# Two causal attentions: q and k in two float32r parts instead of three bf16 parts, each head's score products in half of the array's rows

## The edit

q and k are split into two float32r parts (a high one and the rest), and three products of parts are kept. A head then needs 48 rows of stack, or 50 with the two rows of its maxima, and both passes put even heads into rows 0 to 63 of the array and odd heads into rows 64 to 127. The projection writes each part once (no third part, no buffer of the rest), a stack takes 6 copies per head instead of 12 with elements twice as wide, and the maxima are split in 2 VectorE operations instead of 5 and copied in 6 DMAs instead of 3. The second set of q stacks takes over the memory of the parts of group 0. The order of the steps and slots is still made by the same plan.

```diff
@@ -53,21 +53,17 @@
 GH = 4
 NG = H // GH
 VW = D + 1
-PARTS = 3
-Q_PART = [0, 0, 1, 0, 1, 2]
-K_PART = [0, 1, 0, 2, 1, 0]
+PARTS = 2
+Q_PART = [0, 1, 0]
+K_PART = [0, 0, 1]
 NS = len(Q_PART)
 STACK_DMAS = 2 * NS
 
 
 
-
-FIRST_PRODUCTS = 3
 HALF = P // 2
-SLOT_ROWS = [[(s // FIRST_PRODUCTS + odd) % 2 * HALF + s % FIRST_PRODUCTS * D for s in range(NS)] for odd in range(2)]
-MAX_ROW = P - PARTS
-BETWEEN = [(FIRST_PRODUCTS * D, HALF), (HALF + FIRST_PRODUCTS * D, P)]
-FIRST_ROWS = [slice(0, HALF), slice(HALF, MAX_ROW)]
+PRODUCT_ROWS = NS * D
+SCORE_ROWS = PRODUCT_ROWS + PARTS
 LAT = 64
 
 
...
@@ -131,13 +127,12 @@
 
 
     TURN_LAG, LEAD, OUTPUT_LAG, LOADED_AFTER = 1, 3, 4, 2
-    STEP_COST, BURST, LOAD_LENGTH = 300, 6500, 160
+    STEP_COST, BURST, LOAD_LENGTH = 300, 6500, 320
 
     def __init__(self, tile0):
         chunks = [(c, max(0, tile0 - TPC * c)) for c in range(NCH) if TPC * (c + 1) > tile0]
         self.per_group, self.first_chunk = len(chunks), chunks[0][0]
 
-        self.whole_items = len(chunks) if tile0 else 0
         self.items = [(g, c, first) for g in range(NG) for c, first in (chunks if g % 2 == 0 else reversed(chunks))]
         self.steps = [(n, g, c, kt) for n, (g, c, _) in enumerate(self.items) for kt in range(TPC * (c + 1))]
         self.diagonal = [s for s, (n, g, c, kt) in enumerate(self.steps) if kt - TPC * c >= self.items[n][2]]
...
@@ -353,8 +348,8 @@
         wo = sb("wo", [P, KT, C])
         with ExitStack() as inner:
             sb = scratch(k, inner)
-            parts, values = sb("parts", [P, NG, PARTS, T], BF16), sb("values", [P, NT, H, VW])
-            stacks = sb("stack_q0", [P, NCH, GH, CH], BF16), sb("stack_k0", [P, NCH, GH, CH], BF16)
+            parts, values = sb("parts", [P, NG, PARTS, T], F32R), sb("values", [P, NT, H, VW])
+            stacks = sb("stack_q0", [P, NCH, GH // 2, CH], F32R), sb("stack_k0", [P, GH // 2, T], F32R)
             project(k, layer, xT, parts, values, stacks)
             attend(k, ATTENTION[layer], parts, values, o, stacks, wo, k["a"]["L0_attn_Wo" if layer == 0 else "L1_attn_Wc"])
         if layer:
...
@@ -604,18 +590,14 @@
                     if what == "split":
                         m = u
                         dve.wait_ge(S["high"], m + 1)
-                        if m >= 2:
-                            dve.wait_ge(S["low"], m - 1)
-                            dve.wait_ge(S["mid"], m - 1)
-                        high = parts[:, m // NCH, 0, (m % NCH) * CH:(m % NCH + 1) * CH]
+                        high = parts[:, m // NCH, 0, (m % NCH) * CH:(m % NCH + 1) * CH].bitcast(F32)
+                        low = parts[:, m // NCH, 1, (m % NCH) * CH:(m % NCH + 1) * CH]
                         if rot:
                             dve.wait_ge(S["v"], m + 1)
-                            dve.tensor_tensor(rbuf[:, m % 2, :], vbuf[:, m % 3, :], high, ALU.subtract)\
-                                .then_inc(S["rest"], 1)
+                            dve.tensor_tensor(low, vbuf[:, m % 3, :], high, ALU.subtract).then_inc(S["low"], 1)
                         else:
-                            dve.scalar_tensor_tensor(out=rbuf[:, m % 2, :], in0=ps[:, place["qk", m] % 8, :],
-                                                     scalar=qscale[:, 0:1], in1=high, op0=ALU.mult, op1=ALU.subtract)\
-                                .then_inc(S["rest"], 1)
+                            dve.scalar_tensor_tensor(out=low, in0=ps[:, place["qk", m] % 8, :], scalar=qscale[:, 0:1],
+                                                     in1=high, op0=ALU.mult, op1=ALU.subtract).then_inc(S["low"], 1)
 
             @block.gpsimd
             def _(pool):
...
+                            pool.wait_ge(S["low"], u - 2)
                         pool.tensor_tensor(vbuf[:, u % 3, :], prod[:, u % 2, 0, :], prod[:, u % 2, 1, :], ALU.add)\
                             .then_inc(S["v"], 1)
-                    if what == "split":
-                        m = u
-                        pool.wait_ge(S["rest"], m + 1)
-                        pool.wait_ge(S["mid"], m + 1)
-                        cols = slice((m % NCH) * CH, (m % NCH + 1) * CH)
-                        pool.tensor_tensor(parts[:, m // NCH, 2, cols], rbuf[:, m % 2, :], parts[:, m // NCH, 1, cols],
-                                           ALU.subtract).then_inc(S["low"], 1)
     S.end()
 
 
...
     SCORE, SCORE_BANKS, PV, FIRST_PASS = 0, 3, 3, 4
     PROBS, PV_LAG = 3, 2
     with ExitStack() as ctx:
         sb = scratch(k, ctx)
-        stacks = [stacks, (sb("stack_q", [P, NCH, GH, CH], BF16), sb("stack_k", [P, NCH, GH, CH], BF16))]
+        free = parts[:, 0, :, :].rearrange("p s n -> p (s n)").rearrange("p (c h n) -> p c h n", c=NCH, h=GH // 2)
+        stacks = [stacks, (free, sb("stack_k", [P, GH // 2, T], F32R))]
         probs = sb("probs", [P, PROBS, GH, CH])
         osb = sb("o_dims", [P, CH])
         wide_mask, unread = sb("wide_mask", [P, CH], BF16), sb("masked_scores", [P, 2, CH])
-        chunk_max = sb("chunk_max", [P, 2, GH, TPC, NCH])
+        chunk_max = sb("chunk_max", [P, 2, 2, GH // 2, TPC, NCH])
         neg_max = sb("neg_max", [P, 2, GH * TPC])
-        mT = sb("max_rows_f", [GH * TPC, 2, P])
-        mrow = sb("max_rows", [GH * TPC, 2, PARTS, P], BF16)
+        mrow = sb("max_rows", [GH * TPC, 2, PARTS, P], F32R)
         rden = sb("rden", [P, TPC * GH])
 
         with nc.Block() as block:
             @block.sync
             def _(sp):
                 sp.dma_start(wo[:, :, :], wo_in.rearrange("(t p) n -> p t n", p=P)).then_inc(S["w_in"], 16)
-                for r0, r1 in BETWEEN:
-                    for i in range(2):
-                        own = slice(r0, r1 if i else min(r1, MAX_ROW))
-                        c0 = 0 if i else plan.first_chunk
-                        sp.dma_start(stacks[1][i][own, c0:, :, :], stacks[0][i][own, c0:, :, :]).then_inc(S["between"], 16)
+                for half in (0, HALF):
+                    own = slice(half + PRODUCT_ROWS, half + SCORE_ROWS)
+                    sp.dma_start(stacks[1][1][own, :, :].bitcast(F32), stacks[0][1][own, :, :].bitcast(F32))\
+                        .then_inc(S["ones_in"], 16)
                 def rows_after(s):
 
                     for m in plan.steps_slots(s):
                         n, what = plan.slots[m]
                         if what == "maxima":
                             g, c, first = plan.items[n]
-                            sp.wait_ge(S["max_split"], 4 * (n + 1))
-                            for i in range(PARTS):
-                                sp.dma_start(stacks[g % 2][0][MAX_ROW + i:MAX_ROW + i + 1, c, :, :],
-                                             mrow[:, n % 2, i, :]).then_inc(S[f"rows{n}"], 16)
+                            sp.wait_ge(S["max_split"], n + 1)
+                            sp.wait_ge(S["bank_read"], plan.place[n, "maxima"] + 1)
+                            for odd in range(2):
+                                for i in range(PARTS):
+                                    row = odd * HALF + PRODUCT_ROWS + i
+                                    own = slice(odd * GH // 2 * TPC, (odd + 1) * GH // 2 * TPC)
+                                    sp.dma_start(stacks[g % 2][0][row:row + 1, c, :, :].bitcast(F32),
+                                                 mrow[own, n % 2, i, :].bitcast(F32)).then_inc(S[f"rows{n}"], 16)
 
                 rows_after(-1)
                 for s, (n, g, c, kt) in enumerate(plan.steps):
@@ -753,9 +731,11 @@
                     masked = j0 == "all"
                     for j in heads:
                         at = (j // 2) * width if masked else 0
-                        rows = slice(0, MAX_ROW) if n < plan.whole_items else FIRST_ROWS[j % 2]
-                        ins = pe.matmul(banks[j % 2][:, at:at + width], sq[rows, c, j, i * P:(i + 1) * P],
-                                        sk[rows, cc, j, 0:width], start=True, stop=not masked, skip_group_check=True)
+                        rows = slice(j % 2 * HALF, j % 2 * HALF + PRODUCT_ROWS)
+                        ins = pe.matmul(banks[j % 2][:, at:at + width],
+                                        sq[rows, c, j // 2, i * P:(i + 1) * P],
+                                        sk[rows, j // 2, cc * CH:cc * CH + width], start=True, stop=not masked,
+                                        skip_group_check=True)
                         if masked and j % 2:
                             for odd in range(2):
                                 ins = pe.matmul(banks[odd][:, at + width - P:at + width], identb[:, :],
...
@@ -787,9 +767,9 @@
                     slots = plan.steps_slots(s)
                     at = [(len(slots) * i + 2) // 3 for i in range(4)]
                     if kt == 0:
-                        pe.wait_ge(S[f"rows{n}"], 16 * PARTS)
+                        pe.wait_ge(S[f"rows{n}"], 16 * 2 * PARTS)
                         if g:
-                            pe.wait_ge(S["between"], 16 * 4)
```

(77 more changed lines are left out.)

## The computation

```python
def _L0_attn_ref(x, Wq, Wk, Wv, Wo):
    h, d = (16, 16)
    scale = d ** (-0.25)
    q = (x @ Wq).reshape(b, t, h, d) * scale
    k = (x @ Wk).reshape(b, t, h, d) * scale
    v = (x @ Wv).reshape(b, t, h, d)
    dot = jnp.einsum('bqhd,bkhd->bhqk', q, k)
    dot = jnp.where(causal[None, None], dot, -jnp.inf)
    attn = jax.nn.softmax(dot, axis=-1)
    out = jnp.einsum('bhqk,bkhd->bqhd', attn, v).reshape(b, t, h * d)
    return out @ Wo
...
x = _layernorm(x + _L0_attn_ref(x, L0_attn_Wq, L0_attn_Wk, L0_attn_Wv, L0_attn_Wo), axis=-1)
x = _layernorm(x + _L0_ffn_ref(x, L0_ffn_weight, L0_ffn_bias, L0_ffn_delta_w, L0_ffn_delta_act), axis=-1)
x = _layernorm(x + _L1_attn_ref(x, L1_attn_Wq_down, ...), axis=-1)
x = _layernorm(x + _L1_ffn_ref(x, L1_ffn_wqkv, ...), axis=-1)
```

## Where the time went without the edit

| | |
|---|---|
| time, median of 3 runs | 1316.68 us (1315.23 to 1318.43) |
| the profiled execution, span of its slowest core (core 4) | 1321.8 us |
| TensorE matmul busy | 1148.2 us (87%), weight loads 486.2 us (37%) |
| VectorE busy | 882.6 us (67%) |
| ScalarE busy | 737.0 us (56%) |
| GpSimd busy | 252.4 us (19%) |
| L830 exp, ScalarE, x1088 | 496.5 us busy; 254.9 us idle before it, 219.6 of them for L800 |
| L876 maxima, VectorE, x320 | 377.0 us busy; 74.7 us idle before it, 73.2 of them for L757 |
| L800 second-pass scores, TensorE, x1025 | 301.6 us busy |
| L777 value product, TensorE, x2176 | 243.2 us busy |
| L757 first-pass scores, TensorE, x992 | 203.8 us busy |

### One profiled run, no edit

How to read it: one execution, slowest core, us unless ns; L and a number is a source line. 1 busy time by engine, 2 the same in 40 slices (tenths; PEclk the granted TensorE clock), 3 DMA queues, 4 the chain that set the end, 5 groups by cost and what they waited for, 6 DMA issues and landing times. The chain is left out here.

```text
span 1321.8 us, 19316 instructions; the slowest of 8 cores (1304.0 to 1321.8 us)
## 1 busy us (share of the span) xinstructions
PE 1148.2 (87%) x6391; PEld 486.2 (37%) x6454; DVE 882.6 (67%) x1751; ACT 737.0 (56%) x1644; POOL 252.4 (19%) x254
## 2 busy tenths in 40 slices
PE   6778999999999998777988897999883799879987
PEld 3512222223222224664442221322232355655556
DVE  4699988888887652995669874988402576236643
ACT  4326677677777785524523666767861366226641
POOL 4300000002000001123830000100013442243311
PEclk9959999999999999977877889989996799989999
DMA  4524003101300001102231203030003200220000
GB/s 110 101 38 83 1 1 67 31 2 33 65 1 2 1 1 65 37 0 64 50 53 33 42 4 70 2 69 6 0 18 107 52 1 13 81 78 10 1 21 20
DMA packets 55741, 47.55 MB, mean 36 GB/s; under 512 B 20364, under 2 KB 51680, under 8 KB 55264
## 3 DMA queue, kind: packets, MB, share of 16 engines
q1 hardware_dynamic: 55642, 46.32, 15.6%
HBM read 20.24 MB, written 0.66 MB: 16 GB/s over the span
## 5 line engine op out<-in xcount | busy, mean ns | idle before, releaser
L830 ACT ACTIVATE probs<-banks 128x512 f32<-128x512 f32 (+3 forms) x1088 | 496.5, 515 | 254.9 <-PE banks L800 219.6
L876 DVE TENSOR_REDUCE chunk_max<-banks 128x2 f32<-128x1024 f32 x320 | 377.0, 1219 | 74.7 <-PE banks L757 73.2
L800 PE MATMUL banks<-stack_q,stack_k 128*128 128x512 bf16 (+3 forms) x1025 | 301.6, 347 | 14.3 <-ACT probs L830 11.9
L777 PE MATMUL banks<-probs,values 128*17 128x512 f32 (+3 forms) x2176 | 243.2, 520 | 2.4 <-ACT probs L830 1.8
L757 PE MATMUL banks<-stack_k,stack_q 64*128 64x512 bf16 (+5 forms) x992 | 203.8, 384 | 46.2 <-DVE chunk_max L876 16.5
L721 POOL TENSOR_SCALAR_AFFINE_SELECT probs<-probs 128x512 f32<-128x512 f32 x88 | 56.0, 637 | 724.4 <-ACT probs L830 724.4
L800 PEld LDWEIGHTS banks<-stack_q,stack_k 128*128 128x128 bf16 x1088 | 87.8, 97 | 280.7 <-ACT probs L830 191.7
L870 DVE CUSTOM_DVE_ANT_0 masked_scores<-banks,wide_mask 128x384 f32<-128x384 f32 x192 | 112.0, 620 | 31.5 <-PE banks L757 25.4
L757 PEld LDWEIGHTS banks<-stack_k,stack_q 64*128 64x128 bf16 (+1 forms) x992 | 49.8, 94 | 201.3 <-issue 85.2
L1477 PE MATMUL banks<-wqkv,hT 128*128 128x512 f32 x132 | 67.7, 658 | 2.6 <-issue 1.6
L1609 ACT ACTIVATE probs_l<-probs_l,nmax 128x256 f32<-128x256 f32 x80 | 40.0, 500 | 52.4 <-DVE nmax L1733 52.2
(11 more groups left out here) (191 smaller groups left out, 1300.0 us busy)
## 6 DMA issues: line engine op xcount, KB each, us to landing
stack_k<-parts SPq DMA_DIRECT2D x192, 64.0 KB, 2.3
stack_q<-parts SPq DMA_DIRECT2D x96, 64.0 KB, 2.3
stack_q<-parts SPq DMA_DIRECT2D x96, 32.0 KB, 2.0
wqkv<-in_L_ffn_wqkv SPq DMA_DIRECT2D x6, 512.0 KB, 19.3
w<-in_L_ffn_w SPq DMA_DIRECT2D x8, 320.0 KB, 3.3
x_tok<-in_L_attn_x SPq DMA_DIRECT2D x4, 512.0 KB, 7.9
rope<-in_c_rope SPq DMA_DIRECT2D x1, 2048.0 KB, 9.2
xpos<-in_c_xpos SPq DMA_DIRECT2D x2, 768.0 KB, 4.9
```

What stands on the lines that cost most here:

```text
L777: ins = pe.matmul(ps[32 * j:32 * j + VW, PV, off:CH], values[:, kt, g * GH + j, :], probs[:, s % PROBS, j, off:CH], start=(kt == 0), stop= ...
L800: pe.matmul(ps[:, SCORE + q % SCORE_BANKS, off:CH], sk[:, kt // TPC, j, (kt % TPC) * P:(kt % TPC + 1) * P], sq[:, c, j, off:CH], start=Tru ...
L830: act.activation(probs[:, s % PROBS, j, off:CH], ps[:, SCORE + q % SCORE_BANKS, off:CH], ACT.Exp)\
L876: dve.tensor_reduce(chunk_max[:, n % 2, j0:j0 + 2, i, cc], banks, AX.X, ALU.max)\
```

## Measured

Change in run time: +7.0%.

The changed kernel takes 1409.28 us (median of 4 runs, 1405.31 to 1412.49) against 1317.56 us of the kernel before in the same runs: 1.070 times as long (95% interval 1.067 to 1.074), about 92 us slower. The prediction was 1284 us and faster.

What follows compares the result with a forecast made beforehand. TensorE was taken to bound the kernel where the change acts. Of about 50 us from pairing heads 1 and 2, 30 were kept, with about 3 from fewer copies, giving 1284 us, range 1258 to 1325.

Steps and rivals of the forecast that it cites:

- a float32r score costs TensorE what a bf16 one does: Score matmuls and weight loads: nothing counted for the type, as nothing in the trace priced it.
- the pairing of heads: Second-pass scores: heads 1 and 2 run together, about 0.25 us a step, about 50 us over 272 steps, 30 kept.
- fewer copies: Ahead of each attention: fewer stack copies save about 3 us together; less split work in the projections counts nothing.
- the clock: Milder form of the slower case: granted clock 1.00 in the attention but 0.81 in the f32 stretch, 600 to 680 us.
- The rival that the prediction named: Float32r matmul or load costs more; at half rate some 0.7 us on a 2.4 us step, about 1450 us; slower 0.18 overall.

## Afterwards

### Why the prediction was wrong

**The main cause is the element type.** The kernel with everything of the change but float32r, its score operands in bf16, takes 1302.9 us: 106 us less than the changed kernel at 1409.3 and 14 less than the kernel before at 1317. The half-array tile didn't cost the 92 us; putting the second pass back over the whole array with float32r kept made the kernel slower still, 1451.5 us.

**That a float32r score costs TensorE what a bf16 one does was the step that failed.** The prediction's sum was 30 us kept from the pairing of heads and 3 from fewer copies. It put the type at nothing, as nothing in the trace priced it, and named it as the risk; it also left the clock at 1.00. The columns stream at the same rate: a second score in the same rows adds 0.23 us. What got longer is the weight load, at full clock 0.18 to 0.19 us against 0.10 (216 and 226 ns on average in the changed kernel, half clock included, against 97). With the second pass over the whole array, where TensorE goes from the second pass to the first or back, the load stands bare, with no matmul of the same kind ahead of it to hide it: a lone score shows 0.50 us instead of 0.39, and 0.43 to 0.44 us pass from one kind to the other instead of 0.32 to 0.33. A step has some four such switches at 0.10 to 0.12 us, and at full clock a step of the first attention is 0.41 us, or 15%, longer than in bf16 (481.8 against 417.6 us for 156 steps). With half tiles, where some loads and matmuls run beside those of the other half, it is 0.20 us, or 8%. The Trainium skill, in "TensorE: Matmul & The Clock Gate", section "Weight-path perf modes — Fast Weight Load (FWL) and DoubleRow", says that the fast weight load is on for 128 weights if the input type is not FP32. The traces agree if float32r counts as FP32 there: at full clock a load of 128 columns took 0.10 us in bf16 and 0.18 to 0.19 in float32r, as in f32 (0.19).

**The half clock was the second half of the cost, and float32r and half tiles bring it together.** The prediction named the clock as a risk, by the 0.81 of a stretch of f32 work; what came was 0.50, the lower level of 1.2 GHz (half clock). The 0.81 wasn't a matter of the type either. In the kernel before, core 0 was granted 0.96 in that stretch, and later, in the bf16 matmuls of the second attention, core 4 stood at 0.81 and core 0 at 1.00 (busy time of PE, PEld, DVE, ACT and POOL, then the clock, DMA share and GB/s; the first two lines are core 0, the last is core 4):

```profile
600.00:680.00 80.00, 65.51 (x201) 35.75 (x199) 48.52 (x86) 37.76 (x68) 51.62 (x35) 0.96 0.22 56
710.00:770.00 60.00, 54.75 (x371) 15.80 (x369) 53.64 (x74) 38.54 (x86) 1.28 (x2) 1.00 0.18 36
710.00:770.00 60.00, 55.32 (x329) 15.26 (x331) 50.90 (x69) 34.83 (x80) 1.27 (x2) 0.81 0.19 38
```

Six of its eight cores had 70 to 75 us of this in the second attention, which took them 276 to 279 us against 273 on the other two; neither the changed kernel nor an experiment had any there. The time at half clock in both attentions, means over the cores, is 63 us in bf16 on the whole array, 141 in bf16 half tiles, 127 in float32r on the whole array and 293 in the changed kernel. From the first of these, half tiles alone add 78 us and float32r alone 64, and both together 230. I count a third of such time as lost, as in the kernels with half tiles steps seen at both clocks took 1.4 to 1.5 times as long at the lower one. For the step from bf16 to float32r in half tiles this gives (293 - 141) / 3 = 51 us by the clock, and 8% of the roughly 650 us that bf16 would take at full clock, 52 us, by the longer steps; together 103, where the two attentions measured 802 - 698 = 104 us.

**That heads in different row tiles run together was right, but the clock took most of the gain back.** In bf16, going from the whole array to half tiles shortens the steps at full clock by 5.5% and 4.9%, 0.15 and 0.11 us a step (22 us in 151 steps of the first attention), so some 36 us over both. The prediction had 0.25 us of TensorE a step, of which it kept 30 us in all. That 30 is near 36 is partly luck: it counted the pair of heads 1 and 2 alone, and in the half tiles the score of head 0 and the first pass start together too (0.01 us apart). And half tiles also cost clock: half clock grows by 78 us, which costs (141 - 63) / 3 = 26, and 10 us are left (measured in the attentions: 707 to 698, and 6 us in the kernel's time). In float32r the tiles save more, 12% and 11% of a step: about 96 us, less (293 - 127) / 3 = 55 by the clock, 41 left (measured: 841 to 802). That they save more because they also hide loads would fit and isn't shown. These sums are estimates: on the whole array the few steps seen at both clocks took 1.6 to 1.7 times as long at half clock, and with that the two clock terms shrink by 3 to 10 us.

**That fewer copies and less split work gain little was borne out.** The kernel with bf16 on the whole array, with two parts, three products and half the copies, takes 1309 us against 1317, and its steps at full clock are those of the kernel before within 0.6%.

**The rival that the prediction named, a dearer float32r matmul or weight load, was the right one, but it was priced for a wrong reason.** Its 1450 us came from float32r streaming at half the rate. The rate is the same, and the price lies in the loads and the clock; that the figure is near the measured 1409 us is luck. The prediction said that nothing in the trace priced the type and ended its range at 1325 us. But the kernel before had already shown what a wide type does to a load: 128 columns of f32 weights took 215 ns on average against 97 in bf16, and 0.19 us at full clock.

```profile
L1477 PEld LDWEIGHTS banks<-wqkv,hT 128*128 128x128 f32 x132 | 27.5, 215 | 35.5 <-issue 35.2
```

**My first theory on the result fell too.** Seeing 1.2 GHz in stretches where TensorE was busy 59.37 of 60 us, I held the half-array tile to be the cause of nearly all. With the second pass over the whole array again the clock was 1.00 from 150 to 300 us, and the kernel took 1451 us. A clock that is low can be the loudest line of the page and only half of the cost.

**What stays open** is what makes the clock fall. The runs show that it falls less with the second pass over the whole array and less with bf16, and that the copies don't bring it: from 150 us to the end of the first attention, over all cores, DMA moved 14 GB/s at half clock and 17 at full clock in the changed kernel, and 1 and 12 GB/s in bf16 half tiles. Adding matmuls of the whole array or of half of it to the changed kernel would tell more, and wasn't tried. The times at half clock are of one execution of each kernel. Nor was the bare load priced by itself, as by a float32r kernel with fewer switches: that it is the load and not another part of a switch rests on the agreement of 0.09 us in the load with the 0.10 to 0.12 us of a switch, and on the second score in a row, whose load of 0.19 us runs under the first score and adds nothing.

### What to carry to other kernels

Price a new element type for TensorE by its weight load as well as by its columns, and count the places in the fixed order where the engine changes tiles or rows: there the load may be bare. Packing heads into row tiles and saving parts gained 14 us of 1317 in bf16, with the third part left out of the scores; see whether the granted clock holds: at 1.2 GHz even the products that were never touched take nearly twice as long. When a change has two parts, run both corners that undo one part before blaming the part whose sign is easiest to see.

### What the runs showed of the hardware

- TensorE busy 59.37 of 60 us with a granted clock of 0.52: a TensorE that looks fully busy can stand at 1.2 GHz. In the kernel before, core 4 was at 0.97 in the same stretch, busy 53.90 us.
- A float32r matmul of 512 columns streams as a bf16 one (0.23 us for the second of two in float32r, about 0.25 for each further one in bf16), with a load of 0.19 us against 0.10.
- The Trainium skill, in "TensorE: Matmul & The Clock Gate", section "The mechanism", says that a weight load overlaps matmuls in flight only when its row group differs; the same section also lets a load into the background weight buffer be pulled ahead of them. Here the second of two scores over the same 128 rows added only 0.23 us in float32r, and both loads, 0.19 us each, were done 0.30 us after the first began, while the first score ran for 0.50. So the row group need not differ, as the second of the two statements has it.
